# A masked depthwise convolution block: nine taps as 32x32 tile products on TensorE

**Trace summary.** How to read it: one execution, slowest core, us unless ns; L and a number is a source line. 1 busy time by engine, 2 the same in 40 slices (tenths; PEclk the granted TensorE clock), 3 DMA queues, 4 the chain that set the end, 5 groups by cost and what they waited for, 6 DMA issues and landing times.

```text
span 497.3 us, 11455 instructions
## 1 busy us (share of the span) xinstructions
PE 456.0 (92%) x4806; PEld 259.2 (52%) x4806; DVE 326.5 (66%) x476; ACT 276.7 (56%) x459; POOL 135.5 (27%) x133
## 2 busy tenths in 40 slices
PE   3987999999999999999797978899999999999993
PEld 2434776677777677766443212355557554444430
DVE  0335669777777777777233253636987499998971
ACT  1985676777777777775599667223322344241331
POOL 3103544444444444434000000120002230242343
PEclk9998999999999999999999696599799999999997
DMA  8200000000000000000000000000000000001022
GB/s 344 121 0 1 3 3 3 1 3 3 4 3 3 3 3 3 3 3 3 1 1 0 1 1 0 0 1 1 0 1 0 1 0 0 2 20 29 18 57 77
DMA packets 1205, 8.95 MB, mean 18 GB/s; under 512 B 256, under 2 KB 256, under 8 KB 768
## 3 DMA queue, kind: packets, MB, share of 16 engines
q1 hardware_dynamic: 1152, 8.19, 4.9%
HBM read 5.78 MB, written 2.41 MB: 16 GB/s over the span
## 4 chain that ended last, share of the span: by engine, by line
PE 72%; ACT 12%; DVE 7%; issue 5%; DMA 2%; POOL 1%; DVEq 0%; ACTq 0%; POOLq 0%; SPq 0%
PE psum L601 15%; PE psum L395 9%; PE psum L384 7%; PE psum L357 4%; PE psum L570 4%; PE psum L410 4%; ACT arena L703 3%; PE psum L363 3%; PE psum L421 3%; PE psum L425 3%; PE psum L492 3%; PE psum L502 3%; ACT arena L699 3%; PE psum L366 2%; PE psum L413 2%
## 5 line engine op out<-in xcount | busy, mean ns | idle before, releaser
L1186 POOL TENSOR_TENSOR arena<-arena 128x588 f32<-128x588 f32 x64 | 75.0, 1172 | 128.3 <-DVE arena L961 128.2
L1116 DVE SCALAR_TENSOR_TENSOR arena<-xn_h,dwork,arena 128x784 f32<-128x784 f32 x90 | 93.9, 1106 | 0.0
L601 PE MATMUL psum<-xn_h,dwork 128*128 128x392 f32 x216 | 76.1, 509 | 0.0
L739 ACT ACTIVATE arena<-arena 128x588 f32<-128x588 f32 x64 | 44.5, 695 | 33.0 <-POOL arena L1186 33.0
L959 DVE TENSOR_TENSOR arena<-psum,early 128x588 f32<-128x588 f32 x64 | 49.1, 768 | 20.5 <-PE psum L384 19.6
L601 PEld LDWEIGHTS psum<-xn_h,dwork 128*128 128x128 f32 x216 | 41.7, 195 | 32.0 <-issue 4.5
L746 ACT ACTIVATE arena<-psum 98x588 f32<-98x588 f32 x64 | 41.9, 655 | 28.7 <-PE psum L395 28.7
L395 PE MATMUL psum<-early,arena 128*98 128x128 f32 x384 | 55.0, 279 | 2.0 <-ACT arena L746 1.9
L961 DVE TENSOR_REDUCE arena<-arena 128x12 f32<-128x588 f32 x64 | 49.0, 766 | 2.2
L384 PE MATMUL psum<-arena 64*49 64x147 f32 x1024 | 46.6, 297 | 2.3 <-DVE arena L959 2.3
L395 PEld LDWEIGHTS psum<-early,arena 128*98 128x98 f32 x384 | 39.2, 127 | 16.0 <-issue 13.1
(11 more groups left out here) (115 smaller groups left out, 697.5 us busy)
## 6 DMA issues: line engine op xcount, KB each, us to landing
x<-x_in SPq DMA_DIRECT2D x2, 1568.0 KB, 9.2
out<-x SPq DMA_DIRECT2D x16, 147.0 KB
late<-late_in SPq DMA_DIRECT2D x1, 1713.5 KB, 14.4
early<-early_in SPq DMA_DIRECT2D x1, 794.5 KB, 4.3
```

The costliest lines, as they stand in the source:

```text
L601: mm = nc.tensor.matmul(psum[:, 2 + 2 * d + bank, 0:CC], diag[b % 2][j], h1[b][:, c * CR + dy:(c + 1) * CR + dy, dx:dx + W], start=j == 0, ...
L739: nc.scalar.activation(score[p], score[p], ACT.Exp).then_inc(p_ready, 1)
L1116: nc.vector.scalar_tensor_tensor(acc, src, weight, acc, ALU.mult, ALU.add).then_inc(tap_added, 1)
L1186: nc.gpsimd.tensor_tensor(v, v, top, ALU.subtract).then_inc(s_shifted, 1)
```

**Timings so far.**

| what | us |
|---|---|
| median of three runs (range) | 498.83 (497.83 to 499.2) |
| the profiled execution's own time | 499.15 |
| its span | 497.3 |
| PE busy, 280 to 330 us | 42.89 of 50, granted clock 0.74 |
| PE / DVE busy, 350 to 380 us | 29.89 / 25.27 of 30, clock 0.89 |
| PE / DVE busy, 400 to 420 us | 19.89 / 20.00 of 20, clock 1.00 |
| PE / DVE busy, 460 to 480 us | 18.96 / 19.59 of 20, clock 1.00 |
| PE / DVE busy, 480 to 497.3 us | 8.38 / 3.72 of 17.3, clock 0.81 |

**Computes.**

```python
def L1(x, ...):                                   # INP, HID, OUP = 24, 144, 24
    logits = conv1x1(x, w_mask) + b_mask
    mask = (logits >= 0)
    mask_dilate = maxpool3x3(mask)
    s = sigmoid(mean(x, (2, 3)) @ w_sal.T + b_sal)
    thr = top_k(s, 72)[0][:, -1:]                 # half of the 144 channels
    vector = (s >= thr)
    h = relu(bn1(conv1x1(x, w_pw1))) * mask_dilate * vector
    h = relu(bnd(dwconv3x3(h, w_dw))) * mask * vector
    h = bn2(conv1x1(h, w_pw2)) * mask
    return x + h
```

**Modification.** The kept channels now lie in nine blocks. Eight belong to one image each and hold, in partition quarters of 32 rows, 64 slots of the upper and of the lower half of the image; the ninth holds the remaining eight slots of all images. A tap of a block is sixteen matmuls of 32x32 with 392 columns: each quarter of the rows times each of four chunks of seven image rows, each into its own 32 output partitions and, by quarter, its own bank. VectorE adds no taps any more. The first ReLU of one block and the second ReLU of two of four banks go to VectorE, with the scales folded into the weights by GpSimd beforehand. The mask of every pixel is computed ahead and kept in x. The pooling sum is accumulated by the MLP's output instructions; the exponential of the sigmoid is a power on GpSimd; the choice of channels is done with accumulating instructions. VectorE also adds the residual.

```diff
-PE_TAPS = (3, 3, 3, 3, 3)
...
+ROUNDS = 4
+BLOCK_OF = ((0, 0), (0, 1), (0, 2), (0, 3), (1, 0), (1, 1), None, (1, 2), (1, 3))
+REST_BLOCK, BLOCKS = 6, 9
+GROUPS = ((0, 1), (2, 3), (4, 5), (6,), (7, 8))
...
+            def pw1(r, n, k):
...
+                for upper, lower, cols in pieces:
+                    for h, rows in enumerate((upper, lower)):
...
+                            for e, b in enumerate(blocks):
+                                quad, i = BLOCK_OF[b]
+                                ins = slice(Q * i, Q * (i + 1))
+                                mm = nc.tensor.matmul(psum[HALF_P * h:HALF_P * (h + 1), bank + e, cols], w1c[quad][ins, Q:3 * Q],
+                                                      x2v[quad][ins, rows, 0:W], start=True, stop=True)
...
+            def taps(r, b, part):
+
+                if part == 0:
+                    pe.wait_ge(diag_ready, BLOCKS * r + b + 1)
...
+                    pe.wait_ge(h1_act, h1_writes(r, rounds_up_to(b), False))
...
+                    if r or b:
+                        pe.wait_ge(h2_act, BLOCKS * r + b)
+                        pe.wait_ge(h2_dve, BLOCKS * r + b)
+                for j in ((0, 1, 2, 3), (4, 5, 6, 7, 8))[part]:
+                    dy, dx = TAPS[j]
+                    for c in range(4):
+                        for quarter in range(4):
+                            rows = slice(Q * quarter, Q * (quarter + 1))
+                            mm = nc.tensor.matmul(psum[Q * c:Q * (c + 1), 4 + 2 * (quarter % 2) + quarter // 2, 0:CC], diag[b % 2][rows, Q * j:Q * (j + 1)],
+                                                  h1[b][rows, CR * c + dy:CR * (c + 1) + dy, dx:dx + W],
+                                                  start=j == 0, stop=j == len(TAPS) - 1)
...
+            def last_image(quad, h, images, bank):
+
+                for a in range(2):
+                    for i in images:
+                        b = BLOCK_OF.index((quad, i))
+                        for c in range(4):
+                            rows = slice(Q * c, Q * (c + 1))
+                            at = NEAR + a * FAR + 1
+                            mm = nc.tensor.matmul(psum[Q * i:Q * (i + 1), bank + c, 0:CC], owned[quad][rows, i, at:at + Q],
+                                                  h2[b][rows, 2 * h + a, :], start=False, stop=a == 1)
...
             def pool(quad):
 
                 dve.wait_ge(x2_ready, NW * (quad + 1))
+                nc.vector.tensor_reduce(pooled[:, quad:quad + 1], row_sums[quad], AX.X, ALU.add).then_inc(pool_done, 1)
...
-                nc.vector.tensor_reduce(pooled[:, quad:quad + 1], x2v[quad][:, 0:H, 0:W], AX.XY, ALU.add).then_inc(pool_done, 1)
...
+            def relu2(r, b):
+                dve.wait_ge(taps_mm, BLOCKS * r + b + 1)
+                nc.vector.tensor_scalar(h2[b][:, 1::2, :], psum[:, 6:8, 0:CC], far_shift(b, 1), 0.0, ALU.add, ALU.max).then_inc(h2_dve, 1)
+
+            def mask_out(m, bank):
+
+                dve.wait_ge(mask_mm, m + 1)
+                quad, first = m // 4, 2 * (m % 4)
+                cols = x[:, quad * HW + first * CC:quad * HW + (first + 2) * CC].rearrange("p (c n) -> p c n", c=2)
+                nc.vector.tensor_scalar(cols, psum[:, bank:bank + 2, 0:CC], neg_bmask, None, ALU.is_ge).then_inc(mask_ready, 1)
...
+            def sal_power(quad):
+                gp.wait_ge(sal_biased, quad + 1)
+                nc.gpsimd.tensor_tensor(s_row[quad], inv_e.broadcast_to([P, MID]), s_row[quad], ALU.pow).then_inc(sal_exp, 1)
```

More of the change, by code:

```diff
@@ L157, in build @@
-        h1 = [h1_cols[0], h1_cols[1], h1_rest, h1_cols[0], h1_cols[1]]
-        dw_part = Carve(dwork, dw_cols)
[L159 to L162, removed]
+        h2 = [arena[:, b * 4 * CC:(b + 1) * 4 * CC].rearrange("p (r n) -> p r n", r=4) for b in range(BLOCKS)]
+        select = [arena[:, 3 * 4 * CC + i * TILES * SEL:3 * 4 * CC + (i + 1) * TILES * SEL] for i in range(QUADS)]
@@ L163, in build @@
+        h1_all = xn_h1.rearrange("p (b r w) -> p b r w", b=5, w=WB)
+        h1 = [h1_all[:, H1_BUFFER[b], :, :] for b in range(BLOCKS)]
+        dw_part = Carve(dwork, dw_cols)
+        diag = [dw_part(len(TAPS) * Q) for _ in range(2)]
+        w1c = [dw_part(3 * Q) for _ in range(QUADS)]
+        rest_far = [dw_part(P + 1) for _ in range(QUADS)]
+        owned = [dw_part(IMGS * OWN_COLS).rearrange("p (i c) -> p i c", i=IMGS) for _ in range(QUADS)]
+        rest_near = dw_part(NEAR)
         pool_bd = [dw_part(P) for _ in range(QUADS)]
-        h3 = [dw_part(CC) for _ in range(2)]
+        h3 = [dw_part(2 * CC).rearrange("p (c n) -> p c n", c=2) for _ in range(2)]
@@ L172, in build @@
+        bn1_scale, bnd_scale, inv_e = sm(TILES), sm(TILES), sm(1)
+        row_lv, row_std, row_scale = sm(Q), sm(Q), sm(Q)
+        row_sums = [sm(NW) for _ in range(QUADS)]
         bn2_scale, bn2_shift = sm(1), sm(1)
@@ L212, in build @@
         VE = 4
[L215 to L233, removed]
@@ L255, in at_end, with near_col @@
[L255 to L264, removed]
[L265 to L267 removed]
+        def near_col(b, c):
+            at = c - TAP0
+            if b == REST_BLOCK:
+                return rest_near[:, at:at + 1]
+            quad, i = BLOCK_OF[b]
+            return owned[quad][:, i, at:at + 1]
@@ new lines, in far_shift, with round_number, on_dve, h1_writes @@
+        def far_shift(b, a):
+            if b == REST_BLOCK:
+                return rest_far[a][:, P:P + 1]
+            quad, i = BLOCK_OF[b]
+            return owned[quad][:, i, NEAR + a * FAR:NEAR + a * FAR + 1]
+        def round_number(n, k):
+            return ROUNDS * n + k
+        def on_dve(b):
+            return b == 1
+        def h1_writes(r, q, dve):
+            done = 0
+            for n, blocks in enumerate(GROUPS):
+                for k in range(ROUNDS):
+                    per_pass = sum(3 if k == 0 else 1 for b in blocks if on_dve(b) == dve)
+                    done += per_pass * (r + (ROUNDS * n + k <= q))
+            return done
@@ L269, in more_passes, with pair_of, rounds_up_to @@
+        def pair_of(n, k):
+            return 2 * ((k + (n >= 3)) % 2)
+        def rounds_up_to(b):
+            return max(ROUNDS * n + ROUNDS - 1 for n, blocks in enumerate(GROUPS) if b in blocks)
         def more_passes(engine, body):
@@ L527, in gather_first, with gather_images @@
                 mm.then_inc(gather_mm, 1)
-            def gather_rest(g):
+            def gather_images(g, bank):
                 quad = g % QUADS
-                pe.wait_ge(gathered, 2 * g + 1)
-                for u in range(PAIRED):
+                near, far = slice(TAP0, BN1 + 1), slice(BND, TAP0)
+                for part, (cols, width, at) in enumerate(((near, NEAR, 0), (far, FAR, NEAR), (far, FAR, NEAR + FAR))):
                     for t in range(TILES):
[L535 to L538, removed]
+                        for i in range(IMGS):
+                            rows = slice(Q * i, Q * (i + 1))
+                            chosen = t * SEL + (1 + part) * P
+                            mm = nc.tensor.matmul(psum[:, bank + i, at:at + width], select[quad][rows, chosen:chosen + P],
+                                                  L("mix", t, TILES)[rows, cols], start=t == 0, stop=t == TILES - 1)
+                mm.then_inc(gather_mm, 1)
@@ L539, in gather_rest @@
+            def gather_rest(g, bank):
+                quad = g % QUADS
+                for t in range(TILES):
+                    nc.tensor.matmul(psum[:, bank, 0:P + 1], select[quad][:, t * SEL:t * SEL + P],
+                                     L("mix", t, TILES)[:, 0:P + 1], start=t == 0, stop=t == TILES - 1)
+                for h in range(2):
+                    outs = slice(HALF_P * h + Q * quad, HALF_P * h + Q * (quad + 1))
                     for t in range(TILES):
-                        at = t * SEL + PAIRED * P + quad * HALF_P
@@ new lines, in mask_logits, with last_rest @@
+            def mask_logits(m, bank):
+                quad, first = m // 4, 2 * (m % 4)
+                for e in range(2):
+                    c = first + e
+                    mm = nc.tensor.matmul(psum[:, bank + e, 0:CC], L("wmask"), x2v[quad][:, c * CR:(c + 1) * CR, 0:W],
+                                          start=True, stop=True)
+                mm.then_inc(mask_mm, 1)
+            def last_rest(quad, h, bank):
+                for c in range(4):
+                    rows = slice(Q * c, Q * (c + 1))
+                    nc.tensor.matmul(psum[:, bank + c, 0:CC], rest_far[quad][rows, 0:P], h2[REST_BLOCK][rows, 2 * h + quad, :],
+                                     start=True, stop=False)
@@ new lines, in last_image @@
+            def last_image(quad, h, images, bank):
+                for a in range(2):
+                    for i in images:
+                        b = BLOCK_OF.index((quad, i))
+                        for c in range(4):
+                            rows = slice(Q * c, Q * (c + 1))
```

(330 more changed lines are left out.)

506 lines of the change are left out of this document (145 added, 361 removed).

**Effect.** Run time went up by 1.1%.

The changed kernel takes 505.96 us (median of five, 502.81 to 506.61) against 498.87 (five, 497.83 to 501.38): ratio 1.0113, interval 1.0083 to 1.0143. It is 1.1% slower. 453 was predicted, with 430 to 485 as the range.

The account below looks back on a forecast made before the run. It took TensorE, with all nine taps as overlapping tile products, to bound the convolution. First taps at 334 us, plus 61 taps, 35 other products, 8 waits and 14 for the end gave 452 us span, 453 as time, range 430 to 485.

Parts of the forecast that it names:

- the start of the taps: Before the convolution: first taps stay near 338.6 us, less 5 us for dropped pooling sum and table loads, giving 334.
- Sixteen tiles overlap: Convolution taps on TensorE: the 32x32 tile products run at once, so a tap of a block costs 0.67 to 0.85 us.
- the forecast's slower side: Convolution taps: only four tiles overlap at 32x32, 2.7 us a tap, taps 217 us, kernel about 610; chance of slower 0.11.
- The tap term: All nine taps of all blocks on TensorE: 81 taps at 0.75 us each, 61 us.
- The sum behind it: After the first taps start: 61 us of taps, 35 us of other TensorE products, 8 us of waits.
- The end: End of the kernel: 14 us for the last blocks, outputs and store.
- The second choice of channels: TensorE products of the second channel choice, after the first tap: 5 us, within the 35 us of other products.
- the other terms: After the first tap: first 1x1 products 11 us, masks 11, last products 8, and waits 8.
- ScalarE and VectorE hide: During the convolution: ScalarE's evictions, some 42 us, and VectorE's remaining work, 50 us, both hide.

**Why the prediction was wrong: the step that failed, and the steps that held.**

**Main cause of the outcome.** The change also moved the exponential of the sigmoid from ScalarE to a power on GpSimd. On 128x144 values it takes 23.3 us, twice, and VectorE, which does its work in program order, waits for it 19.8 and 13.9 us; TensorE stands behind VectorE both times, 19.8 and 11.7 us. With a multiply in the power's place, and nothing else altered, the kernel took 469.55 us instead of 505.96. This multiply version, as it is called below, chooses other channels but has the same instructions, so the two powers cost 36.4 us. With the exponential back on ScalarE, which computes the same as the changed kernel, it took 476.53 us, 29.4 less than the changed kernel and 4.5% less than the kernel before. And with the power alone put into the kernel before, that took 545.5 us (one run) instead of 498.82.

**The step that failed** is the one that set the start of the taps. It kept them near the old 338.6 us and took 5 us off "for the dropped pooling sum and table loads". So it counted what the change takes away. These are the rows of that in the kernel before, 280 to 345 us:

```profile
L1049 DVE TENSOR_REDUCE small<-x 128x1 f32<-128x3136 f32 x2 | 6.8, 3420 | 0.1
L827 ACT ACT_TABLE_LOAD x2 | 2.6, 1283 | 0.0
L822 ACT ACT_TABLE_LOAD x1 | 1.3, 1283 | 0.0
L827 ACT ACTIVATE small<-small 128x144 f32<-128x144 f32 x2 | 0.6, 324 | 0.0
```

It put no price at all on what replaces the exponential. No row of the kernel before had a power on GpSimd, so none could be read; that should have widened the range upwards. The taps started at 365.45 us instead of the forecast's 334. With the multiply they started at 330.72, 3.3 us before it.

**"Sixteen tiles overlap" held.** A tap of a block is sixteen products of 32x32, and all 81 taps took 77.1 us of TensorE, nowhere near the 217 us of the forecast's slower side (only four at a time, 610 us in all). It was a step beyond what had been read: the attention's tiles gave 2.0 / 0.66 = 3.0 and 0.33 / 0.11 = 3.0 times, where the forecast says three to four, and no row had sixteen at once. The Trainium skill, "TensorEngine Tiling (Array Packing)", section "Key Properties", says that different tiles can load weights and multiply in parallel; the trace agrees, as one tap's sixteen 392-column products take 0.90 us at full clock and one product of full size 0.67.

**The tap term was mis-sized.** 0.75 us a tap was taken, 61 us in all, with 0.85 as the upper bound; measured were 0.90 us at clock 1.00 and, with the stretches at lower clock, 79.0 us in the multiply version. That is 18 us. In a run whose tap products took 196 columns instead of 392 a tap took 0.57 us, well over half, so columns are not all of it.

**The sum behind it holds with that size.** From first taps to the end of the last, 61 + 35 + 8 = 104 us were predicted, and the multiply version took 451.1 - 330.7 = 120.4, so the taps' 18 us are about as large as the excess of 16. The end took 467.5 - 451.1 = 16.4 us against 14. The second choice of channels was mis-sized too: from 360.8 to 370.1 us, 9.4 against 5; the other terms together came out about 6 us below theirs. So without the powers the kernel would have lain within the range, 16.6 us above the 453, and by errors that partly cancel.

**"ScalarE and VectorE hide" held** once the power is out. The multiply version from 380 to 420 us, as length, busy us of PE, PEld, DVE, ACT and POOL, then the granted clock, the DMA share and GB/s:

```profile
380.00:420.00 40.00, 40.00 (x1071) 20.65 (x1039) 6.20 (x6) 14.38 (x29) 2.02 (x3) 1.00 0.02 4
```

TensorE is busy for all of it, with VectorE at 6.2 and ScalarE at 14.4 of these 40 us. It did not hold for VectorE while it waited for GpSimd, and that is where idle capacity did not help.

**What to carry to other kernels.**

When a change moves one small operation to another engine, price the operation where it lands, by its function and not by its shape: a multiply and a power on the same 128x144 tile differed by 54 times on GpSimd. A long instruction off the critical path becomes the critical path if an in-order engine waits for it between other duties, and here two such instructions on a 144-column tile gave back more than the 22 us that the rest of the change had brought. When the first profile of a large change is bad, look for the row whose mean ns does not fit its shape, and swap that single operation for a cheap one before judging the rest.

**What the runs showed of the hardware that was not expected.**

GpSimd's elementwise power took 23,316 ns for 144 columns, 162 ns a column, and the multiply of the same shape 428 ns whole. No other width was run. The Trainium skill, "GPSIMD Engine Reference", section "3.1 Elementwise — side-by-side cycle accounting", states 4497 ns for an add of 2048 columns; by columns that would be an estimate of 0.32 us for 144. The 0.43 us of the multiply is a third above it, the power over 70 times.

TensorE can be busy by its row and still be granted the lower clock. Windows of the multiply version, with the columns as above, the first two over gathers with 32-row tiles (L523), the third over the taps that follow the second gather:

```profile
316.00:322.00 6.00, 6.00 (x120) 6.00 (x116) 0.00 (x0) 0.00 (x0) 0.00 (x0) 0.50 0.01 3
361.00:370.00 9.00, 8.13 (x160) 7.61 (x159) 0.00 (x0) 0.68 (x2) 0.00 (x0) 0.76 0.01 2
370.00:381.00 11.00, 11.00 (x282) 6.03 (x286) 1.03 (x1) 4.18 (x11) 0.67 (x1) 0.73 0.01 3
```

In the first stretch TensorE is busy throughout at the lower of its two levels, 1.2 GHz. It did not lose the clock there: it was at 0.50 already from 308 to 311 us, where TensorE was busy for 1.53 of 3.00 us, and stayed there from 311 to 316, busy for 4.97 of 5.00. In the second gather it did lose it, from 1.00 before 362.5 us to 0.50 from 366.5 to 370, although TensorE was idle for only 0.9 of the 9 us. The five taps behind it took 7.09 us at 0.59 where five took 4.52 at 1.00 elsewhere in the same run. What in the gathers keeps the clock low or lets it fall was not tried.
